# Loading the weights of each mixing step in one transfer from a step-ordered array, and reloading an image slot in one transfer

## What was changed

The weights are reordered on the host: one array of 8 steps, each [128 partitions, 4096 values], in which a partition's values for a step are one run of 16 KB; each step is one transfer of 2 MB, in place of eight of 512 KB for two steps with runs of 512 bytes. The output channel is innermost, so both matmul operands are read without a stride. Four raw buffers replace two pairs, steps 0 to 3 are loaded into slots of images 11 to 14 once they are stored, and steps 4 to 7 each when the step four earlier has been mixed. `prepare` writes only the negated imaginary part and subtracts the identity in place (two operations for three), and the second product's operand is a two-part access pattern. Low rows get three slots. An image slot is reloaded in one transfer of 2 MB when all nine stores of its image have landed.

```diff
             def reload(b):
                 k = b % XS
-                for i, (lo, hi) in enumerate(PIECES):
-                    sp.wait_ge(x_out[k][i], (16, 16 * G4, 16 * G4)[i] * (b // XS))
-                    sp.dma_start(X[k][lo:hi], image(x, b)[lo:hi]).then_inc(x_in[k], 16 * (hi - lo) // M1)
+                stored(b - XS)
+                sp.dma_start(X[k], image(x, b)).then_inc(x_in[k], XIN)
...
-            def load_weights(r, s):
-                i, run = r % 2, 2 * M2 * RI
-                for g in range(G4):
-                    t0 = NI * (g if s == 0 else G4 - 1 - g)
-                    src = (w1, w2)[s].rearrange("d c t q r -> c d (t q r)")[:, :, t0 * M2 * RI + r * run:
-                                                                            t0 * M2 * RI + (r + 1) * run]
-                    dst = raw_at[i][s][C * g:C * (g + 1), :WCH]
-                    sp.dma_start(dst.rearrange("p (d n) -> p d n", d=C), src).then_inc(w_in[i][s], 16)
+            def load_weights(n):
+                sp.dma_start(work[:, RAW_AT[n % 4]:RAW_AT[n % 4] + WN], w[n]).then_inc(w_in[n % 4], 16)
...
             for b in range(B):
-                if b == B - 1:
-                    sp.wait_ge(u_ready, NQ * B)
-                    sp.wait_ge(modes_done, 2 * B)
-                    load_weights(1, 1)
                 store(b)
                 if b + XS < B:
                     reload(b + XS)
-                elif b in (B - 5, B - 4):
+                elif b < B - 1:
                     stored(b)
-                    load_weights(0, b - (B - 5))
-                elif b == B - 2:
-                    stored(b)
-                    load_weights(1, 0)
+                    load_weights(b - (B - XS))
 
             stored(B - 1)
-            load_rows(0)
-            load_rows(1)
-            for n in range(NI):
+            for n in range(LS):
+                load_rows(n)
+            for n in range(NI + 1):
+                if n < 4:
+                    sp.wait_ge(mixed, MIXES * (n + 1))
+                    load_weights(n + 4)
                 if n >= 1:
                     store_rows(n - 1)
-                    if n + 1 < NI:
-                        sp.wait_ge(l_out[(n - 1) % 2], 16 * 2 * G4 * ((n - 1) // 2 + 1))
-                        load_rows(n + 1)
-                r = (n + 3) // 2
-                if n >= 1 and r < NI // 2:
-                    sp.wait_ge(mixed, MIXES * (2 * r - 2))
-                    load_weights(r, (n + 1) % 2)
+                if n >= 2 and n + 1 < NI:
+                    sp.wait_ge(l_out[(n - 2) % LS], 16 * 2 * G4 * ((n - 2) // LS + 1))
+                    load_rows(n + 1)
...
-                nc.gpsimd.tensor_tensor(swapped[:, :, :, 1], raw[:, :, :, 0], eye3, ALU.add)
-                nc.gpsimd.tensor_scalar(swapped[:, :, :, 0], raw[:, :, :, 1], -1.0, 1.0, ALU.mult, ALU.mult)
-                nc.gpsimd.tensor_tensor(raw[:, :, :, 0], raw[:, :, :, 0], eye3, ALU.add).then_inc(w_ready, 1)
+                raw = RAW[n % 4][:, s]
+                nc.gpsimd.tensor_scalar(NEG[n % 2][:, s], raw[:, :, 1, :], -1.0, 1.0, ALU.mult, ALU.mult)
+                nc.gpsimd.tensor_tensor(raw[:, :, 0, :], raw[:, :, 0, :], eye3, ALU.add).then_inc(w_ready, 1)
...
-                        nc.tensor.matmul(o[s], operand[:, q, 0], RAW[i][s][:, :, e, kw, :], start=True, stop=False)
+                        nc.tensor.matmul(o[s], operand[:, q, 0], RAW[n % 4][:, s, kw], start=True, stop=False)
                     for s, operand in halves:
-                        last = nc.tensor.matmul(o[s], operand[:, q, 1], SWAPPED[e][s][:, :, kw, :], start=False,
+                        last = nc.tensor.matmul(o[s], operand[:, q, 1], turned(n, s, kw), start=False,
                                                 stop=True)
```

More of the change, by code:

```diff
@@ L52 @@
 BDW = G4 * B
-WCH = C * 2 * M2 * RI
+WN = 2 * M2 * RI * C
+NEG_N = 2 * M2 * C
+LS = 3
 DP = C // 2
@@ L56 @@
 MBS = C * MODE
+WORK = XS * PIX + 2 * FSZ
 XIN = 16 * 4
@@ L92, with build @@
 NCONST = H + W + 2 * MODE + 2 * MODE + 2 * W + P + C
-def build(nc, x, w1, w2, tables, out):
+def build(nc, x, w, tables, out):
     ctx = ExitStack()
@@ L115, in build @@
         spec = sb("spec", NI * ROW2)
-        rows4 = sb("rows4", 4 * PIX)
-        row5 = sb("row5", PIX)
-        fbuf = sb("fbuf", 2 * FSZ)
+        work = sb("work", WORK)
         ubuf = sb("ubuf", C * UW)
@@ L130, in build @@
         eps = sb("eps", 2)
-        quarter = [rows4[:, i * PIX:(i + 1) * PIX] for i in range(4)]
-        half_f = [fbuf[:, i * FSZ:(i + 1) * FSZ] for i in range(2)]
-        X = (quarter + [row5[:, :]])[:XS]
+        F0 = XS * PIX
+        X = [work[:, i * PIX:(i + 1) * PIX] for i in range(XS)]
+        half_f = [work[:, F0 + i * FSZ:F0 + (i + 1) * FSZ] for i in range(2)]
         Xwc = [v.rearrange("p (w c) -> p w c", c=C) for v in X]
@@ L145, in build @@
         MB = mb[:, :]
-        MBv = MB.rearrange("p (d q r) -> p q d r", q=M2, r=RI)
+        MBv = MB.rearrange("p (d m) -> p m d", m=MODE)
         BDS = KQ * RI * BDW
@@ L154, in build, with turned @@
         YL = [spec[:, n * ROW2:(n + 1) * ROW2].rearrange("p (d m) -> p d m", m=P) for n in range(NI)]
[L157 to L163, removed]
+        assert WN <= PIX and 2 * NEG_N <= FSZ
+        RAW_AT = [(B - XS + i) % XS * PIX for i in range(4)]
+        NEG_AT = [F0 + i * NEG_N for i in range(2)]
+        RAW = [work[:, o:o + WN].rearrange("p (s q r d) -> p s q r d", s=2, q=M2, r=RI) for o in RAW_AT]
+        NEG = [work[:, o:o + NEG_N].rearrange("p (s q d) -> p s q d", s=2, q=M2) for o in NEG_AT]
+        def turned(n, s, q):
+            o = (s * M2 + q) * C
+            neg, real = NEG_AT[n % 2] + o, RAW_AT[n % 4] + RI * o
+            return bass.AP(work, neg, [[WORK, P], [real - neg, RI], [1, C]])
+        L = [ubuf[:, 0:PIX], X[(B - 1) % XS], half_f[1][:, 0:PIX]]
         Lcw = [v.rearrange("p (w c) -> p c w", c=C) for v in L]
@@ L198, in build @@
         added = sem("added")
-        w_in = [[sem(f"w_in{i}_{s}") for s in range(2)] for i in range(2)]
+        w_in = [sem(f"w_in{i}") for i in range(4)]
         w_ready = sem("w_ready")
@@ L207, in build @@
         cor_added = sem("cor_added")
-        l_in = [sem(f"l_in{s}") for s in range(2)]
-        l_out = [sem(f"l_out{s}") for s in range(2)]
+        l_in = [sem(f"l_in{s}") for s in range(LS)]
+        l_out = [sem(f"l_out{s}") for s in range(LS)]
         MIXES = 2 * NU
@@ L253, in stored @@
                     sp.wait_ge(piece, (16, 16 * G4, 16 * G4)[i] * (b // XS + 1))
-            def load_weights(r, s):
-                i, run = r % 2, 2 * M2 * RI
-                for g in range(G4):
-                    t0 = NI * (g if s == 0 else G4 - 1 - g)
-                    src = (w1, w2)[s].rearrange("d c t q r -> c d (t q r)")[:, :, t0 * M2 * RI + r * run:
-                                                                            t0 * M2 * RI + (r + 1) * run]
-                    dst = raw_at[i][s][C * g:C * (g + 1), :WCH]
-                    sp.dma_start(dst.rearrange("p (d n) -> p d n", d=C), src).then_inc(w_in[i][s], 16)
+            def load_weights(n):
+                sp.dma_start(work[:, RAW_AT[n % 4]:RAW_AT[n % 4] + WN], w[n]).then_inc(w_in[n % 4], 16)
             def load_rows(n):
                 src = low_rows[n, 0:P * PIX].rearrange("(p x) -> p x", p=P)
-                sp.dma_start(L[n % 2], src).then_inc(l_in[n % 2], 16)
+                sp.dma_start(L[n % LS], src).then_inc(l_in[n % LS], 16)
             def store_rows(n):
@@ L273, in store_rows @@
                         dst = out[:, s * (H - M1) + NI * g + n].rearrange("b w c -> b (w c)")
-                        sp.dma_start(dst, L[n % 2][part]).then_inc(l_out[n % 2], 16)
+                        sp.dma_start(dst, L[n % LS][part]).then_inc(l_out[n % LS], 16)
             for b in range(XS):
@@ L287, in _ @@
                     reload(b + XS)
-                elif b in (B - 5, B - 4):
+                elif b < B - 1:
                     stored(b)
-                    load_weights(0, b - (B - 5))
-                elif b == B - 2:
-                    stored(b)
-                    load_weights(1, 0)
+                    load_weights(b - (B - XS))
             stored(B - 1)
-            load_rows(0)
-            load_rows(1)
-            for n in range(NI):
+            for n in range(LS):
[4 more added lines that the diff above has]
+                    load_weights(n + 4)
                 if n >= 1:
                     store_rows(n - 1)
-                    if n + 1 < NI:
-                        sp.wait_ge(l_out[(n - 1) % 2], 16 * 2 * G4 * ((n - 1) // 2 + 1))
-                        load_rows(n + 1)
-                r = (n + 3) // 2
-                if n >= 1 and r < NI // 2:
-                    sp.wait_ge(mixed, MIXES * (2 * r - 2))
-                    load_weights(r, (n + 1) % 2)
-            store_rows(NI - 1)
-            for s in range(2):
-                sp.wait_ge(l_out[s], 16 * 2 * G4 * (NI // 2))
```

(38 more changed lines are left out.)

## The computation

```python
# x: (16, 128, 128, 32) f32; w1, w2: (C=32, D=32, M1=32, M2=32, 2) f32
def _gn(v, G=32, eps=1e-05):            # one channel per group: mean and variance over H, W
    ...
    return ((g - m) / jnp.sqrt(s + eps)).reshape(v.shape)

def _L0_conv_ref(x, w1, w2):
    ...
    ft = jnp.fft.rfft2(xc, axes=(-2, -1)) / scale
    w1c = w1[..., 0] + 1j * w1[..., 1]
    w2c = w2[..., 0] + 1j * w2[..., 1]
    ft = ft.at[:, :, :m1, :m2].set(einsum('bctq,dctq->bdtq', ft[:, :, :m1, :m2], w1c))
    ft = ft.at[:, :, -m1:, :m2].set(einsum('bctq,dctq->bdtq', ft[:, :, -m1:, :m2], w2c))
    out = jnp.fft.irfft(ft, n=W, axis=-1) * scale      # inverse along W only
    return jnp.transpose(out, (0, 2, 3, 1))

x = x + _L0_conv_ref(_gn(x), w1, w2)
```

## Baseline

| | |
|---|---|
| time, median of 3 | 593.63 us |
| profiled execution: its time / its span | 591.65 us / 589.9 us |
| busy: PE, DVE, ACT, POOL | 78%, 62%, 64%, 55% |
| DMA of the whole span | 118.75 MB, 201 GB/s |
| share of the chain that ended last, from 300 us on: issuing weights (L262) | 10.6% |
| first row of mixing products | 351.3 us |
| low-row store of the last image issued | 372.6 to 376.5 us, landed 385.5 us |
| low rows of step 0 landed | 393.3 us |
| last correction ended | 576.4 us |

### One profiled run, no edit

How to read it: one execution, slowest core, us unless ns; L and a number is a source line. 1 busy time by engine, 2 the same in 40 slices (tenths; PEclk the granted TensorE clock), 3 DMA queues, 4 the chain that set the end, 5 groups by cost and what they waited for, 6 DMA issues and landing times.

```text
span 589.9 us, 12932 instructions
## 1 busy us (share of the span) xinstructions
PE 458.0 (78%) x4992; PEld 402.2 (68%) x4992; DVE 366.7 (62%) x673; ACT 379.3 (64%) x994; POOL 327.3 (55%) x329
## 2 busy tenths in 40 slices
PE   0799999999999999999999957949940299139860
PEld 0787888888888888888888736848840288138850
DVE  3559767867876796688675606338860087308870
ACT  1888878888797888878888665737750078218400
POOL 3276697678669766966886995606030543073000
PEclk9999999999999999999999967869995599759975
DMA  8901668768866876786597549975798997982886
GB/s 358 386 2 56 181 189 236 191 169 239 237 181 181 241 186 227 186 242 177 177 229 179 166 142 183 241 293 108 225 233 235 203 272 159 246 219 108 164 267 142
DMA packets 42668, 118.75 MB, mean 201 GB/s; under 512 B 3568, under 2 KB 36336, under 8 KB 36464
## 3 DMA queue, kind: packets, MB, share of 16 engines
q1 hardware_dynamic: 42608, 117.93, 74.0%
HBM read 67.58 MB, written 50.33 MB: 200 GB/s over the span
## 4 chain that ended last, share of the span: by engine, by line
PE 40%; DVE 17%; DMA 11%; SPq 11%; ACT 9%; issue 7%; POOL 2%; POOLq 0%; DVEq 0%
PE bank L584 9%; PE bank L597 7%; DVE rows L468 7%; SPq L262 5%; ACT fbuf L419 5%; PE bank L570 4%; PE bank L615 4%; PE bank L616 4%; PE bank L647 3%; PE bank L645 3%; SPq L274 3%; DVE rows L542 2%; SPq L242 2%; DVE row L468 2%; PE bank L670 2%
## 5 line engine op out<-in xcount | busy, mean ns | idle before, releaser
L419 ACT ACTIVATE fbuf<-bank,mb 128x128 f32<-128x128 f32 x512 | 158.6, 492 | 19.7 <-PE bank L584 17.9
L455 ACT ACTIVATE bd<-spec 32x256 f32<-32x256 f32 x256 | 107.5, 420 | 98.7 <-PE bank L647 95.2
L468 DVE TENSOR_TENSOR rows<-bank,rows 128x512 f32<-128x512 f32 x104 | 115.0, 1176 | 40.9 <-PE bank L570 40.9
L584 PEld LDWEIGHTS bank<-const,bd 128*128 128x128 f32 x1024 | 128.0, 195 | 17.4 <-issue 14.3
L584 PE MATMUL bank<-const,bd 128*128 128x128 f32 x1024 | 135.1, 279 | 2.5 <-ACT fbuf L419 2.5
L378 POOL TENSOR_TENSOR ubuf<-fbuf,mb 128x512 f32<-128x512 f32 x64 | 82.1, 1283 | 44.0 <-issue 40.8
L570 PE MATMUL bank<-const,ubuf 128*128 128x128 f32 x512 | 80.0, 290 | 15.2 <-DVE rows L468 10.9
L570 PEld LDWEIGHTS bank<-const,ubuf 128*128 128x128 f32 x512 | 66.0, 195 | 27.0 <-issue 26.9
L379 POOL TENSOR_TENSOR ubuf<-fbuf,mb 128x512 f32<-128x512 f32 x64 | 82.0, 1281 | 0.0
L326 POOL TENSOR_SCALAR bd<-rows 128x512 f32<-128x512 f32 x52 | 60.7, 1168 | 29.6 <-PE bank L584 24.1
L474 DVE BATCH_NORM_STATS2 mb<-rows 128x6 f32<-128x256 f32 x208 | 70.9, 442 | 8.3 <-DMA rows<-x_in_dram 8.3
(11 more groups left out here) (70 smaller groups left out, 783.1 us busy)
## 6 DMA issues: line engine op xcount, KB each, us to landing
out_dram<-rows SPq DMA_DIRECT2D x13, 1024.0 KB, 7.6
low_rows<-rows SPq DMA_DIRECT2D x104, 128.0 KB
rows<-x_in_dram SPq DMA_DIRECT2D x9, 1024.0 KB
rows<-x_in_dram SPq DMA_DIRECT2D x18, 512.0 KB
rows<-x_in_dram SPq DMA_DIRECT2D x4, 2048.0 KB
rows<-w_dram SPq DMA_DIRECT2D x16, 512.0 KB, 9.7
ubuf<-low_rows SPq DMA_DIRECT2D x4, 2048.0 KB, 8.3
rows<-low_rows SPq DMA_DIRECT2D x4, 2048.0 KB, 9.3
```

The source lines that it names most:

```text
L419: last = nc.scalar.activation(F[:, 1:FW, ch], a_bank[g % 2][:, c * H:(c + 1) * H], ACT.Copy, scale=rstd[:, par * C + ch:par * C + ch + 1])
L455: last = nc.scalar.activation(BD[v % BDN][part, :, :, to * B:(to + 1) * B], sn[part, s, u * KQ:(u + 1) * KQ], ACT.Copy)
L468: nc.vector.tensor_tensor(rows, t_bank[m % 2][:, :].rearrange("p (c w) -> p c w", w=W), rows, ALU.add).then_inc(added, 1)
L584: last = nc.tensor.matmul(a_bank[g % 2][:, c * H:(c + 1) * H], XC[g % NXC][:, c, :], along_h, start=True, stop=True)
```

## On the chip

Run time went down by 10.4%.

The kernel with the change took 531.2 us (median of 4 runs, 530.87 to 533.05); the kernel before took 592.86 us beside it (median of 4). The ratio is 0.896, with a 95% interval from 0.892 to 0.900: 10.4% faster. The profiled span fell from 589.9 to 529.1 us, by 60.8 us.

What follows compares the result with a forecast made beforehand. The prediction took the image phase as bound by PE and the mixing phase by transfers. From 593.6 us, -54 for weight waits, -5 for the last image's store and +10 for longer steps gave 545 us, 8 times in 10 between 533 and 562.

Steps and rivals of the forecast that it cites:

- The main cause: Mixing phase: PE's two waits of 32.0 and 21.7 us, for operands whose weights haven't landed, should both go: -54 us.
- the term for what comes back: Mixing phase: steps of 17 to 18 us instead of 16.4, with 8.4 MB of weights squeezed in: +10 us in all.
- The start of the phase, -5 us: Last image's store no longer stands behind four slow weight issues, and its rows have less traffic ahead: -5 us.
- The reload: Image phase: the reload of an image slot lands about 4 us later and is expected to stay hidden.
- The way to no gain that was feared: Image phase: late reload collides with next image's stores; 11 reloads add 4 to 5 us each, ending at 595 us.

## Looking back

### Why the prediction was wrong

**The main cause was foreseen.** The kernel gains because PE no longer halts for weights that are asked for late and arrive slowly: two halts of 32.0 and 21.7 us are gone. In the kernel before, DVE's first copies of mixing steps 1 and 7 lie 157.7 us apart. Of the six steps between them, the two that had to wait for weights took 50.9 and 39.8 us, and the four others 16.75 us each on average. The excess of the two is 57.1 us. In the kernel after the same span is 103.4 us: 54.2 of the 60.8 us by which the profiled span fell. With the loads put back to their old places in the queue, everything else new, PE again stood still twice, for 33.1 us in all, and the kernel took 560.9 us against 531.2.

**Where it failed: the term for what comes back.** The forecast was 545 us, 533 at the lowest; 531.2 were measured. The sum was 593.6 - 54 - 5 + 10, and the +10 was the wrong term: steps were to stretch to 17 or 18 us, since 8.4 MB of weights were to be squeezed in beside low rows that by themselves need 255 GB/s, near the 230 to 270 GB/s of the busiest stretches. Steps took 17.2 us on average instead of 16.75, which is 0.5 us times six, 2.9 us and not 10. Not even these 2.9 us are waits for transfers: once the first rows were there, DVE waited 0.3 us for low rows and GpSimd not at all for weights. What they are was not tried. The removed waits were 57.1 us and not 54, the start of the phase gave 5.7 us and not 5, and the last step no longer waits for its rows (the end of the phase is 0.8 us shorter). Together that is 11.7 of the 13.8 us between forecast and measurement; most of the rest is that the timed medians differ by 62.4 us and the profiled spans by 60.8.

**Why the +10 was too large.** The rate of the old kernel's busy stretches in the mixing phase was taken for what the chip can move, but it was the rate at that kernel's transfer shape. Its own page spoke against it:

```profile
DMA  8901668768866876786597549975798997982886
GB/s 358 386 2 56 181 189 236 191 169 239 237 181 181 241 186 227 186 242 177 177 229 179 166 142 183 241 293 108 225 233 235 203 272 159 246 219 108 164 267 142
```

Each value is a fortieth of the span, 14.7 us. The first two, 358 and 386 GB/s at a DMA share of eight and nine tenths, are the loads of whole images, with 16 KB for each partition and no stores beside them; the 27th, 293 GB/s, holds the first low rows (383 to 398 us). Between 400 and 500 us the DMA engines were busy for a share of 0.90 and moved 210 GB/s before; they were busy for 0.94 and moved 290 GB/s after; with the weights put back to transfers of 512 KB in runs of 512 bytes, at their new early places, they were busy for 0.99 and moved 238 GB/s, and the kernel took 552.4 us. So the 8.4 MB of weights find room in the new shape, which moves more in the same busy time. In the old shape more than the +10 would have come back: in the kernel of 552.4 us these six steps took 125.0 us, 21.5 more than the 103.4, and DVE waited 21.6 us for low rows after the first.

The trace agrees in direction, with 238 / 0.99 = 240 against 290 / 0.94 = 309 GB/s, 22% less, for a mixture of weights and other traffic. The Trainium skill's table of Specifications on the same page puts the least transfer for line rate at 512 bytes; here the kernel with 512-byte runs moved well less than the one with longer ones, and the measurement decides.

**Early and long both matter, and not as a sum.** Against the kernel after, short runs alone cost 22 us, late places alone 30 us, and both 44 us; with two slots for low rows as well it is 48 of the 62 us that the whole change is worth. Two slots alone cost 9 us by the medians, 11 by the ratios. Short runs hurt in two ways. At the late places they prolong the wait for weights (PE's two halts grew from 33.1 to 44.5 us). At the early places the weights are in time, but their issues held the one queue until 410.9 us and moved the first store of corrected rows from 398.4 to that time, so that DVE waited for low rows. How much of that is the held queue and how much the lower rate was not separated. The 30 us of the late places are rather too high, by some 6 us by estimate: GpSimd there built both halves of its operands, 6.6 us of work, only when all of a step's weights were in.

**The start of the phase, -5 us: the size was right, the reason was half of it.** The forecast was that the last image's store would no longer stand behind four slow weight issues. It begins at 363.1 us instead of 370.1. Only 2.8 us of these 7 are that (the last addition had ended at 367.3). The other 4 come from the additions themselves, which now end at 363.1: GpSimd prepares the first weights in 3.4 us per half where it took 5.0, twice in the middle of the last image's work, so mixing begins at 348.0 instead of 351.3, and PE's first products took 5.4 us where they took 6.1. This is read from the two traces and was not tried by itself.

**The reload was judged rightly.** One transfer of an image slot after all stores was to land some 4 us later and stay hidden. It starts 3.9 us later (255.5 against 251.6), no engine waits for x between 30 and 330 us, and with the three pieces put back the profiled span was 529.2 us against 529.1. The way to no gain that was feared, a late reload colliding with the next image's stores and adding 4 to 5 us per image, did not occur: the next store starts at 259.9 us in the kernel after and at 260.0 before.

**What stays open:** 14 of the 62 us came with none of place, runs and slots. 6.3 of them are the start of the phase. For the rest there are two candidates that weren't tried: the scattered source of the old weight loads, and the 32 partitions that each of them filled, where the loads of the test filled 64. The second half of a pair's weights took 17.8 and 18.0 us from issue to use in the kernel before, and 13.2 and 13.0 in the kernel with place, runs and slots put back.

### What to carry to other kernels

When a stall is removed, price what comes back from the rate of transfers shaped like the new ones: the DMA share beside the GB/s of a stretch tells whether an old rate can be relied on (here 210 GB/s at 0.90 before and 290 at 0.94 after). In a queue that issues in order, a load has two costs, when it is asked for and how long its issue holds up what stands behind it; asking early helps only as far as the issue is cheap (0.4 us for a transfer of 2 MB here; 28.9 us for eight of 512 KB in short runs, ahead of the first store). And where most of a step repeats, count the undisturbed steps and the long ones apart: the excess of the two long ones, 57.1 us, is within 3 us of the 54.2 that the six steps became shorter.

### What the runs showed of the hardware

Three things were not expected. First, moving the output channel to the innermost place took mixing's strided reads away from PE: at a granted clock of 1.00 a unit of mixing (64 recorded matmuls) took 2.25 us before (410.10 to 412.35 us) and 2.02 after (438.51 to 440.53 us). But it gave the copies of the products on DVE a stride of 256 bytes between written elements:

```profile
L528 DVE COPY mb<-bank 128x512 f32<-128x512 f32 x4 | 2.8, 690 | 1.0 <-PE bank L647 1.0
```

This is the kernel before, 404 to 420 us (busy us, mean ns, idle before); the same stretch of the kernel after has:

```profile
L514 DVE COPY mb<-bank 128x512 f32<-128x512 f32 x4 | 4.2, 1061 | 1.8 <-PE bank L632 1.8
```

The copy went from 690 to 1061 ns with pairs of adjacent elements given up for single ones, 1.5 us more per step, where PE gained about 0.9 in its four units. DVE is now as busy as PE between 400 and 500 us (87.4 and 86.5 us), where it had 53.4 against 63.4 us before, so it is nearer to being the step's limit than it was.

Second, GpSimd's subtraction of the identity became slower per instruction, from 1.9 to 2.4 us for the same 1024 elements per partition, with the identity read as 32 adjacent values instead of one value repeated, and the weights adjacent instead of 8 bytes apart. Which of the two did it was not tried. `prepare` gained only because it has two operations now and not three.

Third, the weight transfers of 2 MB took 8.3 us from issue to landing in the median but 22.0 at the longest, issued right behind the loads of three steps' low rows. What a transfer takes alone is no measure of what it takes in such a phase, and here loads asked for early enough hid it.
